# Interaction and measurement in one stage: the first half measured beside the last tile, and the late weights split in the value phase

## The chip, the cores and the metric

One NeuronCore of a Trainium2 chip runs the whole kernel in one launch. The metric is the device time of that launch in microseconds (us). The kernel uses all five engines: TensorE (PE) for matrix products and transposes, VectorE (DVE) and ScalarE (ACT) for elementwise work, GpSimd (POOL) for some elementwise work and for one of the two DMA queues, and SyncE (SP) for the other DMA queue. Each engine runs its own instructions in order; they wait for each other through semaphores.

## The reference, cut to what matters

A recommendation tower over 1024 rows: `r_x` (1024 x 2048) goes through two encoders and an attention over four nodes of 512 features, with a real and an imaginary part. What the change touches is what follows the attention:

```python
attn_r = out_r @ Wo_r.T + bo_r;  attn_i = out_i @ Wo_i.T + bo_i      # B x 4 x 512 each
R = einsum('bnd,ned->bne', attn_r, int_Wr) - einsum('bnd,ned->bne', attn_i, int_Wi)
I = einsum('bnd,ned->bne', attn_r, int_Wi) + einsum('bnd,ned->bne', attn_i, int_Wr)
phase = arctan2(Ii * Rj - Ri * Ij, Ri * Rj + Ii * Ij)                # for each pair of nodes i, j
f = cos(phase) * strength[..., None]
sup_r = einsum('bijd,bjd->bd', f, R);  sup_i = einsum('bijd,bjd->bd', f, I)
norm = sqrt(sum(sup_r ** 2 + sup_i ** 2) + 1e-08);  sup_r, sup_i = sup_r / norm, sup_i / norm
mr = sup_r @ meas_Mr.T - sup_i @ meas_Mi.T;  mi = sup_r @ meas_Mi.T + sup_i @ meas_Mr.T
amp = sqrt(mr ** 2 + mi ** 2)
z = gelu(layernorm(amp @ post_W.T + post_b) * post_g + post_be)
h = relu(concat(z, r_x) @ W_top1 + b_top1);  h = relu(h @ W_top2 + b_top2);  y = h @ W_top3
```

`strength` is looked up in four tables by the ids of each row. Everything is float32.

## The kernel before

Each float32 operand of a product is split into a high and a low part in the format fp32r, and a product is three matrix products (high x high, high x low, low x high) summed in PSUM. The high part is a copy on ACT, the low part a subtraction on DVE (in the encoder on POOL).

The kernel is a row of stages, each a block of five instruction streams, with a barrier of all engines between stages: the encoders, the scores, the value stage, the interaction stage, the measurement stage. The order of the work within a stage is written out by hand: functions named `order` say in which order the pieces stand on each engine.

**The value stage** (`value_stage`) works on 8 tiles of 128 rows. For a tile it forms values, weighs them by the attention weights and projects them (`project`, L928 to L944) in four column blocks `j` of about 5.6 us; ACT and DVE drain the projection into `a_out` (L852, L990), and SP stores it to `a_t` in two halves (`store`, L775), after `j` = 1 and after `j` = 3. SP then loads the attention states of the tile after next (`load_s`, L761). PE does not wait between tiles in this stage unless a drain is late.

**The interaction stage** (`interact_stage`) has 32 units, one per tile and node. PE forms for a unit R as two banks (`acc_r1`, `acc_r2`) and I as one (`acc_i`), 48 matrix products of 128x512. The banks are double buffered: unit `g` may start when DVE has drained unit `g` - 2 (L1209). ACT copies R and I out (L1114, L1116), DVE subtracts the second bank of R (L1283). POOL loads the input of unit `g` when PE is through with unit `g` - 2 (L1232). DVE and ACT do the interaction in 16 half tiles (`h` = 0 and 1, 256 of the 512 features). `order` (L1066) puts the units of the next tile between the three parts of a half tile: `begin`, unit `2h`, `middle`, unit `2h + 1`, `end`. `begin` on DVE is the test for zero, the cosines and the sines (L1303 to L1305); on ACT it is 12 scaled copies (L1164, L1171), and for `h` = 0 a square of the previous tile's sum ahead of them (L1145). `middle` on DVE is 8 and 4 multiply-adds and two whole-width operations; on ACT 12 more scaled copies (L1183), and for `h` = 0 the scaling of the previous tile by its norm (`normalise`, L1151). That scale is a power of -0.5 which POOL computes (`root`, L1246), in order with its loads: `root` of tile T stands right ahead of the load of unit 4T + 13. `end` is the rest of the sum on DVE, and on ACT the logarithm and exponential for the next half tile. The sum of a tile lies in `sup` (L1362) and is stored to `sup_d` by SP (L1093); DVE may write `sup` again when that store has landed (L1359).

PE is done with its 32 units before DVE and ACT have done the last two half tiles, and then has nothing to do until the measurement stage.

**The measurement stage** (`measure_stage`) loads five weights and splits them, 512 rows (four tiles) at a time loads the sums back (`sup_row`), turns them on PE (`turn_sup`, L1589, 8 tiles through two banks, with a copy on ACT L1491 and a subtraction on DVE L1700 each), measures them (`measure`, L1594, four column blocks of 48 products), and takes the amplitude on ACT and DVE (L1506 to L1521, L1707 to L1718). The layer `post`, the layer norm, gelu, the layers `top` and the last layers follow. On PE the order is turn first half, measure first half, turn second half, post of the first half, measure second half, and then the later layers in turn.

## Time and profile before

| | us |
|---|---|
| median of 3 runs (lowest, highest) | 3350.59 (3348.21, 3354.12) |
| the profiled execution's own time | 3349.66 |
| its span, first to last instruction | 3348.0 |

| engine | busy us | share of the span | instructions |
|---|---|---|---|
| PE (matrix products) | 3027.3 | 90% | 15288 |
| DVE | 1324.5 | 40% | 1853 |
| ACT | 1052.6 | 31% | 1474 |
| POOL | 1015.6 | 30% | 473 |

The mean granted clock of TensorE over the span is 0.953 of full. The span's own clock runs from 0 to 3348.0, and all times of the trace below are on it: the value stage lies between 2074 and 2574, the interaction stage between 2574 and 3120, the measurement stage from there to the end. A line of the trace's timeline gives the start, the duration, the engine, the line of the kernel, the operation, what it writes and reads, and in brackets how long the engine was idle before it and what it waited for. An engine's idle time costs nothing where another engine sets the pace.

### The profile page before, as it was taken

The numbers are of one execution on the slowest core, as the hardware profiler recorded it, in microseconds if no ns is written. First come the engines' busy times: TensorE is split into PE (matmuls) and PEld (weight loads), VectorE is DVE, ScalarE is ACT, GpSimd is POOL, SyncE is SP. The second block draws the span as 40 slices with busy tenths as digits, with TensorE's granted clock in tenths as the row PEclk, the third lists the DMA queues.
The fourth block names the chain that finished last, engine by engine and source line by source line (L and its number), as shares of the span: only waits on it lengthen the run. The fifth ranks groups of instructions, "written<-read, shape, count | busy, mean of one in ns | idle before, by whom it ended". The sixth has DMA issues, their size and how long they took to land. (4 is left out here: it accounts for less than half of the span.)

```text
span 3348.0 us, 39061 instructions
## 1 busy us (share of the span) xinstructions
PE 3027.3 (90%) x15288; PEld 2482.5 (74%) x15288; DVE 1324.5 (40%) x1853; ACT 1052.6 (31%) x1474; POOL 1015.6 (30%) x473
## 2 busy tenths in 40 slices
PE   7999999998999999998899996999997888783587
PEld 6878788786878878886788885888886766662465
DVE  1113433202013343300566665343432478778432
ACT  2113222212112222211332323232322365556321
POOL 3444444443444444443333331231321400000000
PEclk9999999999999999999999998899998989986798
DMA  3333233433332223333211102233334322220300
GB/s 139 110 100 98 97 101 106 163 122 108 113 100 97 94 94 116 114 113 126 106 40 39 40 14 79 71 108 115 115 109 146 126 81 82 76 82 25 129 0 13
DMA packets 112271, 310.45 MB, mean 93 GB/s; under 512 B 15634, under 2 KB 49426, under 8 KB 101140
## 3 DMA queue, kind: packets, MB, share of 16 engines
q1 hardware_dynamic: 106516, 275.12, 24.1%
q0 software_dynamic: 5632, 33.62, 3.0%
q8 instruction: 85, 1.39, 0.2%
q14 instruction: 38, 0.31, 0.0%
HBM read 251.55 MB, written 57.15 MB: 92 GB/s over the span
## 5 line engine op out<-in xcount | busy, mean ns | idle before, releaser
L227 POOL TENSOR_TENSOR w_lo<-raw,w_hi 128x1024 fp32r<-128x1024 f32 x272 | 659.4, 2425 | 898.6 <-ACT w_hi L195 898.6
L195 ACT ACTIVATE w_hi<-raw 128x1024 fp32r<-128x1024 f32 x272 | 288.5, 1061 | 1155.4 <-PE acc L261 1145.1
L259 PE MATMUL acc<-w_hi,a_hi 128*128 128x512 f32 x1152 | 457.1, 397 | 44.8 <-POOL w_lo L227 35.2
L260 PE MATMUL acc<-w_lo,a_hi 128*128 128x512 f32 x1152 | 450.6, 391 | 0.0
L261 PE MATMUL acc<-w_hi,a_lo 128*128 128x512 f32 x1152 | 450.4, 391 | 0.0
L259 PEld LDWEIGHTS acc<-w_hi,a_hi 128*128 128x128 f32 x1152 | 217.4, 189 | 100.9 <-issue 35.6
L261 PEld LDWEIGHTS acc<-w_hi,a_lo 128*128 128x128 f32 x1152 | 217.4, 189 | 46.5
L260 PEld LDWEIGHTS acc<-w_lo,a_hi 128*128 128x128 f32 x1152 | 217.6, 189 | 43.2
L557 PE MATMUL qk_acc<-s_hi,qk_hi 128*128 128x512 f32 x512 | 205.0, 400 | 23.2 <-POOL s_lo L524 19.7
L259 PE MATMUL acc<-b_hi,w_hi 128*128 128x512 f32 x512 | 203.2, 397 | 1.6 <-DVE hid_i L335 1.6
L259 PE MATMUL acc<-a_hi,w_hi 128*128 128x512 f32 x512 | 200.0, 391 | 3.2 <-POOL w_lo L227 3.2
L559 PE MATMUL qk_acc<-s_hi,qk_lo 128*128 128x512 f32 x512 | 202.8, 396 | 0.0
L558 PE MATMUL qk_acc<-s_lo,qk_hi 128*128 128x512 f32 x512 | 201.2, 393 | 0.0
L1222 PE MATMUL acc_r<-int_hi,a_in_sb 128*128 128x512 f32 x256 | 114.8, 448 | 94.9 <-DVE ri_rows L1283 72.2
L261 PE MATMUL acc<-a_hi,w_lo 128*128 128x512 f32 x512 | 199.9, 390 | 0.0
L260 PE MATMUL acc<-a_lo,w_hi 128*128 128x512 f32 x512 | 199.7, 390 | 0.0
L261 PE MATMUL acc<-b_hi,w_lo 128*128 128x512 f32 x512 | 199.7, 390 | 0.0
L260 PE MATMUL acc<-b_lo,w_hi 128*128 128x512 f32 x512 | 199.6, 390 | 0.0
L529 POOL TENSOR_SCALAR k_buf<-k_buf 128x1024 fp32r<-128x1024 f32 x32 | 88.7, 2772 | 302.1 <-DVE k_buf L594 302.1
L876 POOL TENSOR_TENSOR blk_hi<-wc_hi,mask 128x1024 fp32r<-128x1024 f32 x32 | 65.4, 2044 | 340.1 <-PE pv_acc L915 260.6
L339 DVE TENSOR_SCALAR hid_i<-acc,b_cols_sb 128x512 f32 (+1 forms) x32 | 22.0, 746 | 331.4 <-PE acc L261 331.4
L297 DVE TENSOR_SCALAR normed<-hid_i,mv,rstd 128x128 f32 (+1 forms) x128 | 98.2, 830 | 136.1 <-PE turn L272 133.8
(256 smaller groups left out, 6389.3 us busy)
## 6 DMA issues: line engine op xcount, KB each, us to landing
raw<-enc_w SPq DMA_DIRECT2D x272, 512.0 KB, 3.5
s_raw<-s_t SPq DMA_DIRECT2D x32, 1024.0 KB, 7.5
a_t<-a_out SPq DMA_DIRECT2D x64, 512.0 KB, 4.4
a_in_sb<-a_t POOLq DMA_DIRECT2D x32, 1024.0 KB, 5.1
hid_r<-x_t SPq DMA_DIRECT2D x8, 1024.0 KB, 8.5
s_t<-hid_r SPq DMA_DIRECT2D x32, 256.0 KB, 3.7
s_t<-hid_i SPq DMA_DIRECT2D x32, 256.0 KB, 3.8
ri_rows<-int_w SPq DMA_DIRECT2D x8, 1024.0 KB, 5.3
```

The source lines that it names most:

```text
L195: act.activation(w_hi[:, u % 2], raw[:, u % 2], ACT.Copy).then_inc(w_hi_done, 1)
L227: pool.tensor_tensor(w_lo[:, u % 2], raw[:, u % 2], w_hi[:, u % 2], ALU.subtract).then_inc(raw_free, 1)
L259: pe.matmul(acc[t][:, :], s_hi, m_hi, start=(k == 0), stop=False)
L260: pe.matmul(acc[t][:, :], s_hi, m_lo, start=False, stop=False)
L261: mm = pe.matmul(acc[t][:, :], s_lo, m_hi, start=False, stop=(k == KT - 1))
L297: dve.tensor_scalar(normed[:, t, :], hid[turn_enc][:, t, bass.ds(c * 512 + jj * P, P)], mv[:, t, 0:1], rstd[:, t:t + 1], ALU.subtract, ALU ...
L529: pool.tensor_scalar(k_buf[:, u % 2, :, 2], k_buf[:, u % 2, :, 0].bitcast(F32), -1.0, None, ALU.mult).then_inc(neg_done, 1)
L557: pe.matmul(out, x_hi, y_hi, start=(k == 0), stop=False)
L558: pe.matmul(out, x_hi, y_lo, start=False, stop=False)
L559: mm = pe.matmul(out, x_lo, y_hi, start=False, stop=(k == DK - 1))
L876: ins = pool.tensor_tensor(blk[:, g % 2].rearrange("p h (n b) -> p h n b", n=N), x.unsqueeze(3).broadcast_to([P, HEADS, N, G]), mask.unsqu ...
L1222: pe.matmul(bank[:, :], s_hi, m_hi, start=start, stop=False)
```

## The change

Four things change.

The interaction and the measurement stage become one, `final_stage`, without a barrier between them. Both use the same PSUM banks (`acc_a`, `acc_b`, `acc_c` and two for turning). In SBUF the arrays of the measurement lie in the places of the interaction's: the weights of node 0 give way to `meas_hi` and `meas_lo`, those of node 1 to `post` and `top1`, those of node 2 to `top2` and the amplitudes, those of node 3 to `sup_hi` and `sup_lo`, the two input buffers to `sup_row`.

The five late weights are split in the value stage: nine pieces of 128x1024, each loaded by SP, copied by ACT, subtracted by DVE, and stored by SP as a high and a low part to `late_w` in device memory. Pieces 0 to 7 stand behind column blocks `j` = 1 and `j` = 3 of tiles 1 to 4, piece 8 behind `j` = 1 of tile 5. There is one buffer, so the load of a piece waits until both stores of the piece before it have landed. POOL loads the split weights (9 x 2 x 512 KB) in the final stage when PE is through with the last tile's units.

In the interaction the functions are cut anew for all tiles: `middle` becomes `cosine` and `sine`, unit `2h` stands between these, and unit `2h + 1` behind `sine`, which now has the sums that were at the start of `end`. On ACT the square of the previous tile moves behind the 12 scaled copies of `begin`, and the scaling by the norm between the squares and the logarithm of `end`. On POOL `root` of tile T moves one load ahead, to the load of unit 4T + 12.

In the last tile, where there are no further units, the measurement of the first half stands beside the interaction: `beside(0, 0)` is the turning of its 8 tiles, `beside(1, 0)` and `beside(1, 1)` are the first two amplitudes. On PE the layer `post` of the first half now stands ahead of the turning of the second half, and so it does on DVE. The eighth tile of sums is turned from `sup` itself, without a store and a load.

```diff
+    def piece_at(tile, j):
+
+        return (tile - 1) * HALVES + j // 2 if tile > 0 and j % 2 == 1 else PIECES
+
...
+            def load_piece(i):
+                if i > 0:
+                    sp.wait_ge(piece_stored, 32 * i)
+                sp.dma_start(piece[:, 1, :].bitcast(F32), piece_src(i)).then_inc(piece_in, 16)
+
+            def store_piece(i):
+                sp.wait_ge(piece_lo, i + 1)
+                for c in range(2):
+                    sp.dma_start(dram["late_w"][c, :, i * PIECE:(i + 1) * PIECE], piece[:, c, :].bitcast(F32)
+                                 ).then_inc(piece_stored, 16)
...
                 for half in range(HALVES):
+                    i = piece_at(tile, half * 2 + 1)
+                    if i < PIECES:
+                        load_piece(i)
                     store(tile, half)
+                    if i < PIECES:
+                        store_piece(i)
             for half in range(HALVES):
                 sp.wait_ge(a_stored[half], 64 * TILES)
+            sp.wait_ge(piece_stored, 32 * PIECES)
...
+                    i = piece_at(tile, j)
+                    if i < PIECES:
+                        act.wait_ge(piece_in, 16 * i + 16)
+                        act.activation(piece[:, 0, :], piece[:, 1, :].bitcast(F32), ACT.Copy).then_inc(piece_hi, 1)
...
+                    i = piece_at(tile, j)
+                    if i < PIECES:
+                        dve.wait_ge(piece_hi, i + 1)
+                        dve.tensor_tensor(piece[:, 1, :], piece[:, 1, :].bitcast(F32), piece[:, 0, :].bitcast(F32),
+                                          ALU.subtract).then_inc(piece_lo, 1)
...
-def interact_stage(nc, ctx, dram, consts):
+def final_stage(nc, ctx, dram, consts):
...
-    def order(unit, begin, middle, end):
+    def order(unit, begin, cosine, sine, end, beside):
 
         for n in range(N):
             unit(0, n)
         for tile in range(TILES):
             for h in range(2):
                 begin(tile, h)
-                if tile + 1 < TILES:
+                if tile == LAST:
+                    beside(h, 0)
+                cosine(tile, h)
+                if tile < LAST:
                     unit(tile + 1, 2 * h)
-                middle(tile, h)
-                if tile + 1 < TILES:
+                sine(tile, h)
+                if tile < LAST:
                     unit(tile + 1, 2 * h + 1)
+                else:
+                    beside(h, 1)
                 end(tile, h)
...
-            for tile in range(TILES):
-                sp.wait_ge(sup_ready, tile + 1)
-                sp.dma_start(dram["sup_d"][tile], sup[:, :, :]).then_inc(sup_stored, 16)
-            sp.wait_ge(sup_stored, 16 * TILES)
+            for tile in range(LAST - 1):
+                store(tile)
+
+            sp.wait_ge(sup_stored, 16 * TPH)
+            sp.wait_ge(i_done, UNITS_ALL - 1)
+            load_sup(0, (0, 1))
+            sp.wait_ge(i_done, UNITS_ALL)
+            load_sup(0, (2, 3))
+            store(LAST - 1)
+            sp.wait_ge(turned, TURN["sup", 1])
+            sp.wait_ge(sup_stored, 16 * LAST)
+            load_sup(1, (0, 1, 2))
+            sp.wait_ge(red_done, 4 * TILES)
+            sp.dma_start(topx[:, :, :], dram["top_x"][0]).then_inc(topx_in, 16)
+
+            sp.wait_ge(row_out, ROW["top", 0] + TPH)
...
-                    invert(0, 0)
-                if h == 0 and tile > 0:
-                    square(tile - 1)
+                    invert_squares(0, 0)
+                    invert_root(0, 0)
                 act.wait_ge(zero_done, v + 1)
                 act.wait_ge(weighted, 2 * v)
...
-            def middle(tile, h):
+            def cosine(tile, h):
+                if h == 0 and tile > 0:
+                    square(tile - 1)
+
...
+            def end(tile, h):
+                later = (tile, 1) if h == 0 else (tile + 1, 0)
+                if later[0] < TILES:
+                    invert_squares(*later)
                 if h == 0 and tile > 0:
                     normalise(tile - 1)
-
-            def end(tile, h):
-                if h == 0:
-                    invert(tile, 1)
-                elif tile + 1 < TILES:
-                    invert(tile + 1, 0)
+                if later[0] < TILES:
+                    invert_root(*later)
...
+            def amplitude(half, j):
+                s = j % 2
+                u = half * DK + j
+                act.wait_ge(b_done, u + 1)
+                if u >= 2:
+                    act.wait_ge(amp_lo_done, u - 1)
+                act.activation(mr[:, s, :], acc_b[s][:, :], ACT.Copy).then_inc(b_out, 1)
+                act.wait_ge(c_done, u + 1)
+                act.activation(mi[:, s, :], acc_c[s][:, :], ACT.Square).then_inc(mi_done, 1)
+                act.wait_ge(mr_done, u + 1)
+                act.activation(mr[:, s, :], mr[:, s, :], ACT.Square).then_inc(mr_squared, 1)
+                act.wait_ge(mag_summed, u + 1)
+                act.activation(mr[:, s, :], mr[:, s, :], ACT.Sqrt).then_inc(amp_done, 1)
+                act.wait_ge(amp_done, u + 1)
...
+            def beside(h, step):
+                if (h, step) == (0, 0):
+                    sup_high(0)
+                if h == 1:
+                    amplitude(0, step)
...
-            order(unit, begin, middle, end)
-            square(TILES - 1)
-            normalise(TILES - 1)
+            order(unit, begin, cosine, sine, end, beside)
+            square(LAST)
+            act.wait_ge(cols_in, 64)
+            amplitude(0, 2)
+            normalise(LAST)
+            amplitude(0, 3)
+            sup_high(1)
+            for j in range(DK):
+                amplitude(1, j)
+            for half in range(NHALF):
...
+            for g in range(UNITS_ALL):
+                rotate(g)
+            turn_sup(0)
+            for j in range(DK):
+                measure(0, j)
+            post(0)
+            turn_sup(1)
+            for j in range(DK):
+                measure(1, j)
...
+            def load_late(i, count, dsts, arrived):
+
+                for c, dst in enumerate(dsts):
+                    pool.dma_start(dst, dram["late_w"][c, :, i * PIECE:(i + count) * PIECE]).then_inc(arrived, 16)
...
             for g in range(2 + TILES // 2, UNITS_ALL):
-                if g % N == 1 and g // N >= 3:
+                if g % N == 0 and g // N >= 3:
                     root(g // N - 3)
                 load(g)
-            for tile in range(TILES - 3, TILES):
-                root(tile)
+
+            pool.wait_ge(i_done, UNITS_ALL - N + 1)
+            load_late(0, 4, [w[:, :, :, :].rearrange("p w k f -> p (w k f)") for w in (meas_hi, meas_lo)], meas_in)
+            root(LAST - 2)
+            pool.wait_ge(i_done, UNITS_ALL - N + 2)
+            load_late(4, 2, [w[:, :, :].rearrange("p k f -> p (k f)") for w in (post_hi, post_lo)], post_in)
+            load_late(6, 2, [w[:, :, :].rearrange("p k f -> p (k f)") for w in (top1_hi, top1_lo)], top1_in)
+            pool.wait_ge(i_done, UNITS_ALL - N + 3)
+            load_late(8, 1, [w[:, :, :].rearrange("p k f -> p (k f)") for w in (top2_hi, top2_lo)], top2_in)
+            root(LAST - 1)
+            root(LAST)
...
+            split(0)
+            order(unit, begin, cosine, sine, end, beside)
+            squared_norm(LAST)
             dve.wait_ge(cols_in, 64)
-            amplitude(0)
+            amplitude(0, 2)
+            amplitude(0, 3)
+            post(0)
             sup_low(1)
-            post(0)
-            amplitude(1)
+            for j in range(DK):
+                amplitude(1, j)
...
-            interact_stage(nc, stage, dram, consts)
-        with ExitStack() as stage:
-            measure_stage(nc, stage, dram, consts)
+            final_stage(nc, stage, dram, consts)
...
+            "late_w": (2, P, PIECES * PIECE),
```

On DVE a half tile with `h` = 0 of the interaction stood so (tile 2; `ri_rows<-ri_rows,acc_r` is the drain of a unit):

```order
L1303 TENSOR_SCALAR zero<-inv 128x1024
L1304 TENSOR_TENSOR cos<-ri_rows,inv 128x1024
L1305 TENSOR_TENSOR sin<-ri_rows,inv 128x1024
L1283 TENSOR_TENSOR ri_rows<-ri_rows,acc_r 128x512
L1317 SCALAR_TENSOR_TENSOR tsum<-zero,strength,tsum 128x256 x8
L1292 TENSOR_REDUCE norm<-im 128x1
L1295 TENSOR_SCALAR norm<-norm 128x1
L1322 TENSOR_TENSOR psum<-psum,term 128x1024
L1327 SCALAR_TENSOR_TENSOR psum<-cos,strength,psum 128x256 x4
L1330 TENSOR_TENSOR psum<-cos,psum 128x1024
L1333 TENSOR_TENSOR tsum<-tsum,psum 128x1024
L1283 TENSOR_TENSOR ri_rows<-ri_rows,acc_r 128x512
```

and stands so now (the drain reads `f_acc_b`):

```order
L1655 TENSOR_TENSOR sin<-ri_rows,inv 128x1024
L1667 SCALAR_TENSOR_TENSOR tsum<-zero,strength,tsum 128x256 x8
L1670 TENSOR_TENSOR psum<-psum,term 128x1024
L1675 SCALAR_TENSOR_TENSOR psum<-cos,strength,psum 128x256 x4
L1642 TENSOR_REDUCE norm<-im 128x1
L1645 TENSOR_SCALAR norm<-norm 128x1
L1633 TENSOR_TENSOR ri_rows<-ri_rows,f_acc_b 128x512
L1683 TENSOR_TENSOR psum<-cos,psum 128x1024
L1686 TENSOR_TENSOR tsum<-tsum,psum 128x1024
L1691 TENSOR_TENSOR qsum<-qsum,zero 128x1024
L1691 TENSOR_TENSOR qsum<-qsum,term 128x1024
L1633 TENSOR_TENSOR ri_rows<-ri_rows,f_acc_b 128x512
```

The first drain moved behind 13 multiply-adds and additions and the norm, the second behind two more additions.

On ACT the same half tile, with `sup<-sup,norm` for the scaling of the previous tile, was

```order
L1145 ACTIVATE im<-sup 128x1024
L1164 ACTIVATE tsum<-zero,strength 128x256 x4
L1171 ACTIVATE psum<-cos,strength 128x256 x4
L1171 ACTIVATE term<-cos,strength 128x256 x4
L1114 ACTIVATE ri_rows<-acc_r 128x512
L1116 ACTIVATE ri_rows<-acc_i 128x512
L1183 ACTIVATE qsum<-sin,strength 128x256 x4
L1183 ACTIVATE zero<-sin,strength 128x256 x4
L1183 ACTIVATE term<-sin,strength 128x256 x4
L1151 ACTIVATE sup<-sup,norm 128x1024
L1114 ACTIVATE ri_rows<-acc_r 128x512
L1116 ACTIVATE ri_rows<-acc_i 128x512
```

and is now

```order
L1282 ACTIVATE im<-sup 128x1024
L1248 ACTIVATE ri_rows<-f_acc_a 128x512
L1250 ACTIVATE ri_rows<-f_acc_c 128x512
L1323 ACTIVATE qsum<-sin,strength 128x256 x4
L1323 ACTIVATE zero<-sin,strength 128x256 x4
L1323 ACTIVATE term<-sin,strength 128x256 x4
L1248 ACTIVATE ri_rows<-f_acc_a 128x512
L1250 ACTIVATE ri_rows<-f_acc_c 128x512
L1263 ACTIVATE inv<-ri_rows 128x1024
L1269 ACTIVATE im<-ri_rows 128x1024
L1288 ACTIVATE sup<-sup,norm 128x1024
```

The square comes after the 12 scaled copies, and the scaling after the second drain and the two squares of the next half tile.

In the value stage SP's queue, which had only the eight stores between two tiles' loads, has this for each of tiles 1 to 4 (the first two pieces are shown; `late_w<-piece` are the stores of a high and a low part):

```order
L777 DMA piece<-meas_w 128x1024
L808 DMA a_t<-a_out 128x4x256 x4
L782 DMA late_w<-piece 128x1024 x2
L777 DMA piece<-meas_w 128x1024
L808 DMA a_t<-a_out 128x4x256 x4
L782 DMA late_w<-piece 128x1024 x2
L794 DMA s_raw<-s_t 128x2048 x2
```

The second piece's load stands behind the first one's stores and waits for them to land, and the loads of the next states stand behind the second one's stores.

## Rows read from the trace of the kernel before

**Rows 1.** Waits of PE from 2440 on: total, times, longest, in us.

```profile
PE m_turn L1578 <- DMA sup_row<-sup_d: 85.2, 1, 85.2
PE acc_r L1222 <- DVE ri_rows L1283: 72.2, 18, 7.1
```

**Rows 2.** Two neighbouring half tiles: length, busy time by engine, granted clock, DMA share.

```profile
2743.80:2770.40 26.60, 22.73 (x94) 18.31 (x93) 22.74 (x32) 16.33 (x32) 1.11 (x2) 0.94 0.24 79
2770.40:2803.20 32.80, 25.59 (x106) 20.38 (x105) 24.16 (x35) 18.43 (x34) 1.62 (x3) 0.95 0.23 81
```

**Rows 3.** Timeline of DVE in these half tiles: the drains of units.

```profile
2750.28 0.69 DVE L1283 TENSOR_TENSOR ri_rows<-ri_rows,acc_r 128x512 f32<-128x512 f32 x1 [3.54 <-ACT ri_rows L1114]
...
2777.25 0.69 DVE L1283 TENSOR_TENSOR ri_rows<-ri_rows,acc_r 128x512 f32<-128x512 f32 x1 [3.89 <-ACT ri_rows L1114]
...
2792.31 0.69 DVE L1283 TENSOR_TENSOR ri_rows<-ri_rows,acc_r 128x512 f32<-128x512 f32 x1 [4.40 <-ACT ri_rows L1114]
```

**Rows 4.** Timelines of ACT and POOL in the first half tile of tile 1.

```profile
2731.26 1.15 ACT L1151 ACTIVATE sup<-sup,norm 128x1024 f32<-128x1024 f32 x1 [7.18 <-POOL norm L1246]
...
2713.64 0.53 POOL L1233 DMA_DIRECT2D a_in_sb<-a_t  x1 [10.34 <-PE acc_i L1224]
2730.08 0.53 POOL L1233 DMA_DIRECT2D a_in_sb<-a_t  x1 [15.91 <-PE acc_i L1224]
```

**Rows 5.** PE behind a wait, and windows (granted clock third from the end).

```profile
2778.04 0.47 PE L1222 MATMUL acc_r<-int_hi,a_in_sb 128*128 128x512 f32 x1 [3.32 <-DVE ri_rows L1283]
...
2779.00:2781.00 2.00, 2.00 (x10) 1.62 (x10) 1.96 (x6) 0.30 (x1) 0.00 (x0) 1.00 0.22 82
...
2794.00:2795.00 1.00, 1.00 (x4) 0.80 (x3) 0.90 (x2) 0.66 (x1) 0.00 (x0) 0.50 1.00 397
```

**Rows 6.** DVE in the last tile: starts of its two half tiles, and the end.

```profile
3068.09 0.68 DVE L1303 TENSOR_SCALAR zero<-inv 128x1024 f32<-128x1024 f32 x1
...
3091.56 0.69 DVE L1303 TENSOR_SCALAR zero<-inv 128x1024 f32<-128x1024 f32 x1
...
3112.03 0.41 DVE L1362 TENSOR_TENSOR sup<-qsum 128x256 f32<-128x256 f32 x1
```

**Rows 7.** ACT and DVE: first half turned (first, last), and first amplitude (first, last).

```profile
3130.91 0.60 ACT L1491 ACTIVATE sup_hi<-m_turn 128x512 fp32r<-128x512 f32 x1 [4.45 <-PE m_turn L1578]
...
3139.98 0.69 DVE L1700 TENSOR_TENSOR sup_lo<-m_turn,sup_hi 128x512 fp32r<-128x512 f32 x1 [0.16 <-ACT sup_hi L1491]
...
3152.74 0.58 ACT L1510 ACTIVATE mr<-m_acc_b 128x512 f32<-128x512 f32 x1
...
3156.63 1.28 ACT L1516 ACT_TABLE_LOAD   x1
...
3159.25 0.69 DVE L1717 TENSOR_TENSOR amp_lo<-mr,amp_hi 128x512 fp32r<-128x512 f32 x1 [1.84 <-ACT amp_hi L1521]
```

**Rows 8.** Chain that ended last: layer `post` of the first half, and its norm.

```profile
3198.66 0.24 PE m_acc_a L1585
...
3209.70 0.70 DVE row L1727
...
3211.89 1.02 POOL post_rstd L1570
```

**Rows 9.** Value stage, tile 1: ACT's last drain and next weighing, SP's stores, DMA.

```profile
2225.16 0.68 ACT L852 ACTIVATE a_out<-wo_acc1i,o_cols_sb 128x512 fp32r<-128x512 f32 x1
...
2232.97 1.09 ACT L841 ACTIVATE oc_hi<-pv_acc 128x512 fp32r<-128x512 f32 x2 [2.03 <-PE pv_acc L915]
...
2215.53 14.55 SPq L779 DMA_DIRECT2D a_t<-a_out  x8
...
2217.00:2219.00 2.00, 2.00 (x20) 1.59 (x18) 0.00 (x0) 0.00 (x0) 0.00 (x0) 1.00 1.00 327
```

**Rows 10.** DMA from 2440 on: KB each, median us from issue to landing.

```profile
m_raw<-top_w SPq DMA_DIRECT2D x1, 512.0 KB, 4.9
sup_d<-sup SPq DMA_DIRECT2D x8, 512.0 KB, 4.3
```

More of the change, by code:

```diff
@@ L35 @@
 EPS = 1e-5
+PIECES = 9
+PIECE = 1024
 TINY = 1e-37
@@ L1083, in _, with store, load_sup @@
         def _(sp):
+            def store(tile):
+                sp.wait_ge(sup_ready, tile + 1)
+                sp.dma_start(dram["sup_d"][tile], sup[:, :, :]).then_inc(sup_stored, 16)
+            def load_sup(half, tiles):
+                for t in tiles:
+                    sp.dma_start(sup_row[:, t], dram["sup_d"][half * TPH + t]).then_inc(sup_in[half], 16)
             sp.dma_start(raw_w(0), dram["int_w"][0]).then_inc(w_in[0], 16)
@@ new lines, in measure @@
+                s = j % 2
+                u = half * DK + j
+                if j == 0:
+                    pe.wait_ge(lo_done, TURN["sup", half] + 2 * DK + 2)
+                if u == 0:
+                    pe.wait_ge(meas_in, 32)
+                    pe.wait_ge(r_out, UNITS_ALL + 2)
+                    pe.wait_ge(i_out, UNITS_ALL)
+                if u >= 2:
+                    pe.wait_ge(b_out, u - 1)
+                product(acc_b[s][:, :], meas(1, 1), b_done)
+                if half > 0 and j < 2:
+                    pe.wait_ge(row_out, ROW["post", 0] + TPH)
+                elif u >= 2:
+                    pe.wait_ge(mr_done, u - 1)
@@ new lines, in unit, with add_squares @@
+            def unit(tile, n):
+                g = tile * N + n
+                if tile == 0 and n < N - 1:
+                    split(n + 1)
+                dve.wait_ge(r1_out, g + 1)
+                dve.wait_ge(r2_done, g + 1)
+                r = ri_rows[:, tile % 2, 0, n, :]
+                dve.tensor_tensor(r, r, acc_b[n % 2][:, :], ALU.subtract).then_inc(r_out, 1)
+            def add_squares(tile, h):
+                v = tile * 2 + h
+                dve.wait_ge(squared, 2 * v + 2)
+                dve.tensor_tensor(inv, inv, im2, ALU.add).then_inc(summed, 1)
@@ new lines, in sine @@
+            def sine(tile, h):
+                v = tile * 2 + h
+                dve.wait_ge(p_steps, 5 * v + 5)
+                dve.tensor_tensor(psum, cos, psum, ALU.mult).then_inc(d_steps, 1)
+                dve.wait_ge(d_steps, 3 * v + 1)
+                dve.wait_ge(t_steps, 8 * v + 8)
+                dve.tensor_tensor(tsum, tsum, psum, ALU.add).then_inc(d_steps, 1)
+                for m, place in ((1, zero), (2, term)):
+                    dve.wait_ge(q_terms, 12 * v + 4 * m + 4)
+                    if m == 2:
+                        dve.wait_ge(q_steps, 3 * v + 1)
+                    dve.tensor_tensor(qsum, qsum, place, ALU.add).then_inc(q_steps, 1)
```

603 lines of the change are left out of this document (248 added, 355 removed).

## The prediction

> **What bounds the kernel now.** I read the waits of PE first. From 2440 on PE waits once for 85.2 us, for the sums to be loaded back, and 18 times, 72.2 us in all, for DVE to drain a unit of the interaction [rows 1]. So in this last quarter PE follows DVE and ACT, and I read these two next. Two neighbouring half tiles last 26.6 and 32.8 us, in which DVE is busy for 22.7 and 24.2 us, PE for 22.7 and 25.6 [rows 2]. DVE's timeline has the rest of it: it idles 3.54 us ahead of the first drain of an `h` = 1 half, and 3.89 and 4.40 us ahead of the two drains of an `h` = 0 half, each time for ACT's copy [rows 3]. Without these waits the halves are 26.6 - 3.54 = 23.1 and 32.8 - 8.29 = 24.5 us: DVE's own work sets this. ACT is late at the first drain because its copy stands behind 12 scaled copies, and at the second because of the scaling by the norm, for which it waits on POOL (7.18 us in tile 1); POOL's power stands behind a load that waits for PE to finish a unit [rows 4]. PE itself needs 10.34 + 0.53 = 10.9 us for a unit that follows another without a wait [rows 4], so 21.8 us for the two of a half tile, less than DVE's.
>
> **The interaction loop.** The change puts the first drain behind 13 more DVE operations and the second behind two more. Counted from the start of an `h` = 1 half: DVE is through with `begin` at 2.9 (2750.28 - 3.54 - 2743.80), and ACT starts its copy of the drained bank at about 5.9 (2750.28 less 0.58, less 2743.80) [rows 2, 3]. DVE now comes to that drain only when the eight and four multiply-adds and one addition are done, at about 9.2, so the 3.54 us of idle go; in an `h` = 0 half ACT has one square more (1.0 us) ahead of the copy, and is still first. The second drain comes at about 15 on DVE; ACT, with 12 more copies of 0.4 us, is there at 12 to 13. POOL's power for the norm is asked for at about 10.5 and stands now behind a load that is free when PE ends a unit at about 9; ACT wants it only at 15.6. Nothing of the 8.29 us is left by this count. What is next late: ACT's two squares for the next half end about 0.3 us before DVE adds them, PE has 1.5 to 3 us of slack in each half, and the store of the sums (4.3 us from issue to landing [rows 10]) is issued at about 17 and wanted at 23.7. So DVE's work is the bound. There are 14 halves with units, 8 of the first kind (two of tile 0) and 6 of the second: 8 x 3.54 + 6 x 8.29 = 78 us saved; tile 1 lost more, some 2 us. I take 79. From above: nothing of DVE's work is removed, so 82 is the most. From below: if PE is slowed behind each short wait it needs 13.5 + 10.9 us for a pair (the 13.5 is its unit after a wait, drained at 2716.6 by DVE and ended at 2730.1 [rows 4]), 24.4 against 23.8, a loss of 8. PE's remaining waits are under 3 us; behind one of 3.32 us the granted clock was still full (2.4 GHz), behind the next, for the drain at 2792.31, it was half (1.2 GHz) [rows 3, 5]. I take no loss.
>
> **The last tile and the measurement.** I lay the new order along the start of the last tile's first half (before: 3068.09), in us from there.
> - To 2.9 `begin`. ACT is free for the turned tiles at 5.9. Eight tiles turned, copied and subtracted took 3130.91 to 3140.67, 9.8 us [rows 7], and DVE and ACT do it before they go on: 15.7.
> - The rest of the half is 3091.56 - 3068.09 - 2.9 = 20.6 us [rows 6]: 36.3.
> - Second half: ACT is free at 42.2. The first amplitude lasted 3152.74 to 3159.94, of which some 0.8 is a wait for PE, so 6.4 with the 1.28 of its table load [rows 7]: 48.6. The rest of the half is 3112.44 - 3091.56 - 2.9 = 18.0: 66.6. The second amplitude stands in it as a chain between both engines, 6.4 less the table load and the two copies that ACT can do early, 4.2: 70.8.
> - The last norm takes 2.6, the third and fourth amplitudes 4.2 each and one copy: 82.
> - PE has done its four column blocks by 69 (each waits for an amplitude two before), so `post` starts at 82. It lasted 11.0 us at full clock (3198.66 to 3209.70 [rows 8]); after 13 us of idle PE starts at half clock, which I put at 2 us more (13.5 - 10.9 = 2.6 is what a unit lost behind a wait [rows 4]): 95.
> - DVE ends the norm of these rows 5.2 us later (POOL's power ends at 3212.91, four operations of about 0.5 follow [rows 8]): 100. The second half is turned only then, another 8 to 10 us: 109, and 2 us for the clock again.
>
> So the second measurement starts at about 111 against 3209.6 - 3068.1 = 141.5: 31 us saved. PE's 85.2 us of waiting do not all go, since the turned tiles and amplitudes now sit on DVE's and ACT's path inside the last tile. What follows, to 3348.0, has the same order. The late weights, 9.4 MB, start when PE is through with unit 29, some 38 us before my zero, and at 327 GB/s [rows 9] take 29 us; the four MB of `meas` are there before 15.7. Bounds: 24 (every added chain 20% longer) to 38 (no clock loss, turning at its best).
>
> **The value stage.** A piece adds one ACT and one DVE operation of 128x1024, about 1.0 and 1.1 us. Behind `j` = 1 both engines idle there, and the piece has long been loaded: nothing. Behind `j` = 3 the load must first wait for the stores of the piece before. SP's stores start at 2215.53; 2.1 MB of `a_t` and 1.05 MB of pieces at 327 GB/s take 9.6 us, landing some 2.7 later (4.3 less the 1.6 that 512 KB take), 2227.9, and the load 4.9 more [rows 9, 10]: 2232.8. ACT has been waiting since 2225.8, 7 us, with the next values' copy queued behind it, and PE needs that copy's other half at 2233.0, when it has ended the next weighing [rows 9]. With copy and subtraction of the piece and of the values, DVE has it at 2235.4: PE loses 2.4 us. Four such places (tiles 1 to 4): 10 us. Bounds: 2 (the stores land 2 us sooner) and 20 (landings 1 us later and half clock behind each wait). The states of the tile after next are asked for some 5 us later, and land about when ACT wants them.
>
> **Sum**, against the profiled execution's 3349.7 (its span is 3348.0, its own time 0.9 below the median of the runs): 3349.7 - 79 - 31 + 10 = 3249.7, and as a median 3250.
>
> **Rivals.**
> - The loop's waits only change place: DVE waits as long for ACT's squares or for the store of the sums as it did for the copy. For it speaks the slack of 0.3 us; against it, that ACT is busy for only 16.3 to 18.4 us of a half [rows 2]. At 3.5 us per half, 14 x 3.5 = 49: 3299.
> - The late weights hold up the store of tile 5's sums, which DVE needs before it writes the next. The stream runs from 13 to 42 in tile 6's first half; the store is issued at 17, wanted at 23.7. If it landed only behind the stream, at 44.7, DVE would lose 21: 3271. Against it: they are on different queues, and stores of sums landed after 4.3 us beside unit loads. The Trainium skill ("DMA: Bandwidth & Descriptors", section "Queues, rings and completion order") says that each DMA engine takes its queue rows in turn, a packet at a time; by that rule the store is not queued behind the stream but shares with it, its 0.5 MB cost some us more and this rival keeps a few of its 21. No row here shows a stream of 9 MB on POOL's queue.
> - The last tile hides nothing: the turned tiles and amplitudes, as links between DVE, ACT and PE, take as much as they took alone. Then the 31 us are missing: 3281.
> - Slower than before: the round trip over device memory at `j` = 3. It decides from (100 + 7) / 4 = 27 us at each of four places on top of the 2.4. The longest that SP's queue could make of it is its whole contents there, 4.2 + 1.6 + 2.1 MB, 24 us, and as much again if the states come late too: 4 x 48 = 192, 3440. The first alone isn't enough.
> - The change doesn't do what it says, as DVE and ACT have no room beside the last tile and the loop's order brings nothing: then only the stall and the barrier are left, within 0.2% of before.
>
> **How the numbers follow.** The forecast has 0.74, with its own range 3238 to 3264; the moved waits 0.07, the late weights 0.09, nothing hidden 0.06, slower 0.02, no effect 0.02. What can be told from no change here is about 0.2%, 7 us. Faster by more: 0.96, within: 0.02, slower: 0.02. The range 3236 to 3284 takes in the forecast's bounds (79 - 8, 31 - 7 and 10 + 10 together give 3275), the late weights and the missing overlap.
>
> **What would show it.** In the profile after: half tiles of 23.1 and 24.5 us, with next to no idle of DVE ahead of L1633; ACT's L1288 without a wait on POOL; the second measurement's start 110 us behind the last tile's; in the value stage four waits of PE of 2 to 3 us for `val_lo`, and ACT waiting about 7 us for `piece`. The prediction is wrong if DVE waits in the loop for the squares or the stored sums, if PE's clock falls in each half, or if POOL is stuck in issuing the late weights while a norm waits for its power.

## The result

Four runs of the changed kernel gave a median of 3235.3 us (3234.5 to 3237.6), beside 3349.4 (3344.9 to 3354.1) for four of the kernel before: the ratio is 0.966, with a 95% interval of 0.9644 to 0.9677. In a second comparison it was 0.9658 (0.9645 to 0.9671). The forecast was 3250 with a range of 3236 to 3284: the direction and most of the size were right, but the saving was 114 us instead of 100, and the time lies just under the range.

The page of the changed kernel: span, then busy time, share and instructions of each engine, then the granted clock and the GB/s moved, both in 40 slices of the span.

```profile
span 3232.7 us, 39101 instructions
PE 3000.6 (93%) x15288; PEld 2468.3 (76%) x15288; DVE 1316.6 (41%) x1857; ACT 1049.3 (32%) x1478; POOL 1022.0 (32%) x480
...
PEclk9999999999999999999899999899999899999898
...
GB/s 144 111 100 98 94 89 122 144 137 110 113 102 98 94 97 104 104 124 121 166 41 41 30 48 6 108 68 137 167 187 118 128 164 85 105 100 206 39 1 13
```

PE issues as many matrix products as before and is busy for 27 us less, because more of them run at full clock (mean granted clock 0.966 of full, before 0.953). The rest of the saving is idle time. The waits of PE in the changed kernel from 2440 on (total, times, longest) answer to [rows 1]:

```profile
PE f_acc_a L1425 <- issue: 20.5, 12, 2.8
...
PE f_turn L1419 <- DVE sup_lo L1721: 19.4, 6, 12.2
PE f_acc_a L1425 <- DVE amp_lo L1737: 13.4, 1, 13.4
PE f_acc_a L1425 <- DVE ri_rows L1633: 10.7, 1, 10.7
PE f_turn L1419 <- DMA sup_row<-sup_d: 10.3, 1, 10.3
```

The 85.2 us for the loaded sums became 10.3. Of the 18 waits for a drained unit, 72.2 us, the profile names only one now, 10.7 us in the loop's first half tile. But nine of the 12 stretches that it names "issue" lie in the loop and end 0.1 us behind a drain by DVE (0.7 to 2.1 us each, 13.2 us in all), so PE still waits there for DVE, only for a shorter time. New are a 13.4 us wait ahead of the layer `post`, for the last amplitude, and most of the 19.4 us around the turned tiles (6.8 us before).

**Where the 115 us of the profiled executions went.** The value stage is measured from SP's first store to POOL's first load of the next stage, first in the kernel before, then in the changed one (start, duration, engine, line, operation, idle time ahead of it):

```profile
2159.23 4.04 SPq L779 DMA_DIRECT2D a_t<-a_out  x4
2574.47 0.78 POOL L1233 DMA_DIRECT2D a_in_sb<-a_t  x1 [47.74 <-POOLq L752]
...
2160.26 4.13 SPq L808 DMA_DIRECT2D a_t<-a_out  x4
2575.83 0.79 POOL L1569 DMA_DIRECT2D a_in_sb<-a_t  x1 [47.66 <-POOLq L770]
```

Four further marks cut both spans in pieces. Before: first half tile of the loop 2655.79, last tile 3068.09 [rows 6], second measurement 3209.50, end 3348.0. These are the marks in the changed kernel, DVE's in the first three rows and PE's first matrix product of the second measurement in the last:

```profile
2658.46 0.69 DVE L1653 TENSOR_SCALAR zero<-inv 128x1024 f32<-128x1024 f32 x1 [2.31 <-ACT inv L1276]
...
2988.97 0.69 DVE L1653 TENSOR_SCALAR zero<-inv 128x1024 f32<-128x1024 f32 x1
...
3024.37 0.69 DVE L1653 TENSOR_SCALAR zero<-inv 128x1024 f32<-128x1024 f32 x1
...
3096.68 0.50 PE L1425 MATMUL f_acc_b<-sup_hi,meas_hi 128*128 128x512 f32 x1 [1.50 <-DVE sup_lo L1721]
```

| piece | before | after | difference | forecast |
|---|---|---|---|---|
| value stage (first store to POOL's first load of the next stage) | 415.2 | 415.6 | +0.3 | +10 |
| around it, to the first half tile | 2240.6 | 2242.9 | +2.3 | 0 |
| loop up to the last tile | 412.3 | 330.5 | -81.8 | -79 |
| last tile and measurement, to the second measurement | 141.4 | 107.7 | -33.7 | -31 |
| from there to the end | 138.5 | 136.0 | -2.5 | 0 |
| sum | 3348.0 | 3232.7 | -115.3 | -100 |

So 10 of the missing 15 us are the value stage's term; the loop, the last tile and the tail brought 2.5 to 2.8 us each more than forecast, and 2.3 us went the other way. Differences of 2 us in the first two rows are scatter: in a second execution of the changed kernel (after_again) the value stage took 417.5 us and the first half tile started at 2652.76.

**The loop.** Two neighbouring half tiles as in [rows 2] (length, busy time of PE, PEld, DVE, ACT, POOL, clock, DMA share, GB/s), and DVE's drains in them as in [rows 3]:

```profile
2728.14:2750.92 22.78, 22.03 (x98) 17.93 (x97) 22.54 (x32) 16.23 (x32) 1.06 (x2) 1.00 0.30 96
2750.92:2775.05 24.13, 22.04 (x91) 17.71 (x90) 23.86 (x34) 18.10 (x34) 1.08 (x2) 0.93 0.30 107
...
2737.19 0.68 DVE L1633 TENSOR_TENSOR ri_rows<-ri_rows,f_acc_b 128x512 f32<-128x512 f32 x1
...
2761.32 0.69 DVE L1633 TENSOR_TENSOR ri_rows<-ri_rows,f_acc_b 128x512 f32<-128x512 f32 x1
2766.78 0.68 DVE L1633 TENSOR_TENSOR ri_rows<-ri_rows,f_acc_b 128x512 f32<-128x512 f32 x1
...
2762.11 0.47 PE L1425 MATMUL f_acc_a<-int_w,a_in_sb 128*128 128x512 f32 x1 [2.09 <-issue]
```

No drain has an idle time in brackets, and DVE is busy for all but some 0.25 us of each half tile: it is the bound. PE starts its next unit at 2762.11, just behind DVE's drain (2761.32 and 0.69 us). These halves are 22.8 and 24.1 us, 0.3 to 0.4 less than forecast; only tile 6 has a longer one (27.65 us), in which DVE waits 3.45 us for the stored sums.

**The value stage.** The place behind `j` = 3 of tile 1, the same as in [rows 9]: SP's issues, then ACT's copy of the piece with its wait, DVE's two subtractions, and the first matrix product that needs the second of them.

```profile
2216.58 3.56 SPq L808 DMA_DIRECT2D a_t<-a_out  x4
2220.18 2.55 SPq L782 DMA_DIRECT2D late_w<-piece  x2
2226.77 0.33 SPq L777 DMA_DIRECT2D piece<-meas_w  x1
...
2230.84 1.06 ACT L892 ACTIVATE piece<-piece 128x1024 fp32r<-128x1024 f32 x1 [3.95 <-DMA piece<-meas_w]
...
2231.94 1.23 DVE L1036 TENSOR_TENSOR piece<-piece 128x1024 fp32r<-128x1024 f32 x1 [4.18 <-ACT piece L892]
2233.08 1.28 DVE L1010 TENSOR_TENSOR val_lo<-v_acc,val_hi 128x512 fp32r<-128x512 f32 x2
...
2233.84 0.47 PE L937 MATMUL v_acc<-wv_hi,s_hi 128*128 128x512 f32 x1
```

ACT does wait for the piece, but 4.0 us and not 7. The first `val_lo` of the pair ends at about 2233.8 (2233.08 and the 0.69 us that one takes), and PE, coming from the weighing, starts at 2233.84 with no wait: the margin is under a tenth of a microsecond. In the other three places PE's product starts 0.5 us behind this `val_lo`, waits 0.18 us for it, and starts 0.7 us behind it. Everything here is 1.05 us later than in the kernel before (SP's stores at 2216.58 instead of 2215.53), so the forecast's own marks read 2229.0 for the landed stores, 2233.9 for the loaded piece and 2236.5 for `val_lo`. Measured were 2226.8, 2230.8 and 2233.8.

### The profile page after: what moved, and what is told of

Read it like the earlier page. It is cut to its first block and busy times, and to the rows that moved or that the text cites. A ratio compares the mean times of both kernels' runs of the same rounds, so it can differ in the third digit from the quotient of the medians.

```text
span 3232.7 us, 39101 instructions
## 1 busy us (share of the span) xinstructions
PE 3000.6 (93%) x15288; PEld 2468.3 (76%) x15288; DVE 1316.6 (41%) x1857; ACT 1049.3 (32%) x1478; POOL 1022.0 (32%) x480
## 5 line engine op out<-in xcount | busy, mean ns | idle before, releaser
L299 DVE TENSOR_SCALAR normed<-hid_i,mv,rstd 128x128 f32 (+1 forms) x128 | 98.2, 832 | 136.0 <-PE turn L274 133.8
L337 DVE TENSOR_TENSOR hid_r<-acc,bias 128x512 f32 (+1 forms) x32 | 21.7, 679 | 316.5 <-PE acc L263 316.5
```

Source lines behind the costliest of these rows:

```text
L299: dve.tensor_scalar(normed[:, t, :], hid[turn_enc][:, t, bass.ds(c * 512 + jj * P, P)], mv[:, t, 0:1], rstd[:, t:t + 1], ALU.subtract, ALU ...
```

## The experiments

All are edits of the changed kernel, run beside the kernel before. Ratios are to that kernel; the first run is the changed kernel itself.

**after_again**

> The changed kernel once more, beside the others: 3235, 0.966 of the kernel before.

Measured: 3233.2 us, ratio 0.9658 (0.9645 to 0.9671). Its profiled execution had a span of 3226.7, and already its last tile started 6 us sooner (2983.00 instead of 2988.97); executions of one kernel differ by that much, so pieces are compared from mark to mark.

### Does anything hang on the round trip of a piece?

The theory: the chain of the forecast is right (stores, load, ACT, DVE, PE), only its durations were too long, so that the real chain just fits. The rival: ACT and DVE have several us to spare there.

**trip_longer1 and trip_longer2**: the piece behind `j` = 3 is loaded once or twice more, one load after the other (`range(1)` in the first).

```diff
+                if i % 2 == 1:
+                    for r in range(2):
+                        sp.dma_start(piece[:, 1, :].bitcast(F32), piece_src(i)).then_inc(piece_pre, 16)
+                        sp.wait_ge(piece_pre, 16 * (i // 2 * 2 + r + 1))
                 sp.dma_start(piece[:, 1, :].bitcast(F32), piece_src(i)).then_inc(piece_in, 16)
```

> Behind j = 3 each piece is loaded twice, the second load issued when the first has landed, so the copy of the piece starts about 3.7 us later at each of four places. Theory: the round trip costs nothing in the changed kernel because it ends about 1 us before PE needs the values behind it, not because nothing hangs on it. Then PE waits 2.5 to 3 us at each of four places, 11 us in all: 3246. Rival (ACT and DVE have several us to spare there, so the forecast's chain of waits was wrong and not only a duration in it): no PE wait, 3235.

> As with one more load, now with two, about 7.4 us later at each of four places. Theory (slack of 1 us): PE waits about 6.5 us at each, 26 us in all, 3261; more if the clock falls behind such a wait. Rival (several us to spare): 3235 to 3245.

Measured: 3257.3 us (0.9734, 0.9721 to 0.9747) and 3270.2 us (0.9765, 0.9752 to 0.9779), 24 and 37 us above the changed kernel. The same place in trip_longer1: ACT's copy, PE's next product, and two windows behind it (third number from the end: granted clock).

```profile
2228.39 1.06 ACT L897 ACTIVATE piece<-piece 128x1024 fp32r<-128x1024 f32 x1 [7.92 <-DMA piece<-meas_w]
...
2231.36 0.80 PE L942 MATMUL v_acc<-wv_hi,s_hi 128*128 128x512 f32 x1 [3.80 <-DVE val_lo L1015]
...
2231.40:2233.40 2.00, 2.00 (x5) 1.63 (x6) 1.69 (x3) 0.00 (x0) 1.13 (x1) 0.50 1.11 404
...
2238.00:2240.00 2.00, 2.00 (x11) 1.65 (x10) 0.20 (x1) 0.00 (x0) 0.00 (x0) 1.00 0.95 373
```

ACT's wait is 7.92 instead of 4.14 us in the same place of after_again, 3.8 more, and PE, which had no wait there, waits 3.80: nothing was to spare. PE lost 17.1 us in four such waits. Behind this one it ran at half clock (1.2 GHz) until about 2237, and this lost clock is, by subtraction, the rest of the 24. The rival falls. My 11 us were too few, since I had assumed 1 us of margin and no loss of clock.

**j3_pieces_out**: the pieces behind `j` = 3 are neither loaded nor split; the piece before them is stored again in their place, so half of the late weights are wrong. ACT and DVE leave out the same pieces, and SP's wait for a piece becomes `sp.wait_ge(piece_lo, i // 2 + 1)`.

```diff
-                    if i < PIECES:
+                    if i < PIECES and i % 2 == 0:
                         load_piece(i)
```

> The pieces behind j = 3 are neither loaded nor split; the piece before is stored in their place (so half of the late weights are wrong). The round trip is gone and the stores are as many. Theory (the pieces cost nothing): 3235, and ACT has no wait for a piece. Rival (the value stage is as long as before by chance: the pieces cost some 10 us and something else in the stage became shorter): 3225.

Measured: 3234.9 us (0.9662, 0.9649 to 0.9675), the same as with them, and no wait of ACT for a piece is left. The value stage took 414.9 us, against 415.6 and 417.5 in the two profiled executions with the pieces. So in these executions the pieces behind `j` = 3 cost 3 us at most, and no chance gain elsewhere hides the forecast's 10. With the two runs above: next to no cost where ACT waits 3.3 to 4.5 us, about 6 us per place at 6.9 to 8.2, about 9 at 10.1 to 12.0.

### What the loop's gain consists of

**unit_early**: the first drain ahead of the cosine part again.

```diff
-                cosine(tile, h)
                 if tile < LAST:
                     unit(tile + 1, 2 * h)
+                cosine(tile, h)
                 sine(tile, h)
```

> In the loop the first drain of a half tile stands again ahead of DVE's and ACT's cosine part; the rest as in the changed kernel. Theory: the loop gained because DVE no longer stands idle ahead of the drain; that idle time (3.54 us in 8 halves, 3.89 in 6) comes back: 52 us, 3287. Rival (the gain came from the norm's moves, and DVE waits for ACT's squares instead once one wait is gone): under 15 us, 3240 to 3250. Second rival (PE, now later served, falls to half clock in each half as well): over 80 us.

Measured: 3281.7 us (0.9806, 0.9789 to 0.9822), 48.6 more. DVE waits in all 14 halves of the loop, 3.55 us on average (total, times, longest), where the expectation had 3.54 in eight and 3.89 in six:

```profile
DVE ri_rows L1633 <- ACT ri_rows L1248: 49.7, 14, 3.6
```

**norm_pool_early**: ACT's `normalise` back ahead of the two squares, POOL's power back behind the load.

```diff
-                if g % N == 0 and g // N >= 3:
+                if g % N == 1 and g // N >= 3:
                     root(g // N - 3)
```

(and `normalise(tile - 1)` stands at the end of `sine` instead of in `end`)

> ACT's scaling by the norm stands again ahead of the two squares, and POOL's power one load later; the rest as in the changed kernel. Theory: only the wait ahead of the second drain of an h = 0 half comes back, 4.40 us in 6 tiles: 26 us, 3261. Rival (DVE comes to the second drain 1 to 2 us later in the new order, so part of the wait stays hidden): 12 to 20 us. Rival (ACT's wait for POOL is hidden altogether by the later drain): 3235.

Measured: 3280.5 us (0.9799, 0.9783 to 0.9816), 47 more, and not 26. DVE's waits for ACT's copy in the whole loop, then one second drain of an `h` = 0 half (tile 1), ACT's scaling, and POOL's load and power:

```profile
DVE ri_rows L1633 <- ACT ri_rows L1248: 48.8, 5, 10.4
...
2725.80 0.69 DVE L1633 TENSOR_TENSOR ri_rows<-ri_rows,f_acc_b 128x512 f32<-128x512 f32 x1 [9.84 <-ACT ri_rows L1248]
...
2724.13 1.15 ACT L1288 ACTIVATE sup<-sup,norm 128x1024 f32<-128x1024 f32 x1 [11.38 <-POOL norm L1582]
...
2722.96 0.53 POOL L1569 DMA_DIRECT2D a_in_sb<-a_t  x1 [11.41 <-PE f_acc_c L1427]
2723.51 0.59 POOL L1582 TENSOR_TENSOR norm<-norm,neg_half 128x1 f32<-128x1 f32 x1
```

The expectation took 4.40 us from one half tile [rows 3] and counted six. That was the shortest wait of its kind. In the kernel before, the second drain of tiles 1 to 5 waited 6.36, 4.40, 6.41, 6.00 and 5.99 us (29.2 in all), and that of tile 6 not at all. This is tile 1 there:

```profile
2732.92 0.69 DVE L1283 TENSOR_TENSOR ri_rows<-ri_rows,acc_r 128x512 f32<-128x512 f32 x1 [6.36 <-ACT ri_rows L1114]
```

Here the same five waits are 9.5 to 10.4 us. In the new order DVE drains the first unit of the half 10.4 us after its start (2710.41 less 2700.04), PE ends the next unit only behind that, and POOL's load stands before the power until then. In tile 1 the second drain comes 1.9 us later in the half than it did in the kernel before, and DVE, without its wait at the first drain, is there 1.6 us sooner; together these make 9.84 out of 6.36. The later drain has made POOL's place more costly than it was: the two moves belong together, and their separate losses (48.6 and 47) add up to more than the 82 that both brought.

**norm_early and root_late** split this in two: only ACT's scaling at its old place, and only POOL's power at its old place.

> Only ACT's scaling by the norm stands again ahead of the two squares; POOL's power keeps its new place ahead of the load. Theory (POOL's place in its queue is what costs in norm_pool_early, where POOL's power stood behind a load that waited 11 us for PE): the power is there 11 us from the half's start, ACT wants it at 13, no wait: 3233 to 3235, perhaps 2 less since the sums are stored sooner. Rival (ACT's place costs by itself): 3245 or more.

> Only POOL's power stands again behind the next unit's load; ACT's scaling keeps its new place behind the squares. Theory: in norm_pool_early the power ended 24 us after the half's start; with the scaling, logarithm and exponential behind it (3.5 us) the next half starts at 27.6 instead of 24.1: 3.5 us in 6 tiles, 21 us, 3255. Rival (ACT's new place hides POOL's): 3235. Rival (as long as in norm_pool_early): 3280.

Measured: norm_early 3231.4 us (0.9652, 0.964 to 0.9665), no difference that these runs can tell from the changed kernel. root_late 3265.0 us (0.9748, 0.9736 to 0.9761), 30 more by the ratios. So POOL's place in its queue is what counts, and ACT's counts only together with it. root_late cost more than my 21 us, for a reason that I had left out:

```profile
2723.80 1.15 ACT L1288 ACTIVATE sup<-sup,norm 128x1024 f32<-128x1024 f32 x1 [8.51 <-POOL norm L1582]
...
2724.98 0.33 SPq L1188 DMA_DIRECT2D sup_d<-sup  x1
...
2729.25 0.42 DVE L1716 TENSOR_TENSOR sup<-psum 128x256 f32<-128x256 f32 x1 [6.00 <-DMA sup_d<-sup]
```

The store of the scaled sums, issued at 2724.98, lands 4.3 us later, and DVE waits for it before it writes the next sums (34.4 us in 6 tiles, where the changed kernel has 3.4 in one); the logarithm and the exponential are done by then.

### The last tile

**nothing_beside**: the turned tiles and the two amplitudes stand behind the last tile on ACT and DVE.

```diff
-                if tile == LAST:
-                    beside(h, 0)
...
-                else:
-                    beside(h, 1)
                 end(tile, h)
+        for h in range(2):
+            for step in range(2):
+                beside(h, step)
```

> The turned tiles and the first two amplitudes of the first half stand behind the last tile's loop instead of beside it; the weights come early as in the changed kernel, and the barrier is gone. Theory: the last tile ends at 44 us from its start, the turned tiles at 54, PE's four column blocks of 11 us at 98, and post(0) starts at 102 instead of 80: 22 us more, 3257; the other 10 or so of what the last tile and the measurement gained belong to the barrier and to the weights that were split there. Rival, as my sum read it (the whole gain of 31 to 34 us is the overlap): 3268.

Measured: 3251.9 us (0.9714, 0.9698 to 0.973), 19 more. PE's first measurement, the layer `post` and the second measurement in it, where the last tile starts at 2982.59:

```profile
3034.86 0.79 PE L1424 MATMUL f_acc_b<-sup_hi,meas_hi 128*128 128x512 f32 x1 [1.42 <-DVE sup_lo L1720]
...
3085.66 0.77 PE L1424 MATMUL f_acc_a<-post_hi,amp_hi 128*128 128x512 f32 x1 [4.09 <-issue]
...
3112.50 0.79 PE L1424 MATMUL f_acc_b<-sup_hi,meas_hi 128*128 128x512 f32 x1 [1.41 <-DVE sup_lo L1720]
```

These are 52.3, 103.1 and 129.9 us behind the last tile's start; in the changed kernel the second measurement comes at 107.7, in the kernel before at 141.4. So of the 33.7 us some 22 are overlap, and 12 are there without it; what else the change did between these marks is to have the weights ready, to take away the boundary between two stages, to turn the eighth tile of sums without a store and a load, and to put `post` ahead of the turning, which works the other way (see turns_first). No run separates these. My sum did not separate them from the overlap either, yet held both.

**turns_first**: the second half is turned ahead of `post` of the first half, as in the kernel before; the same exchange on DVE.

```diff
-            post(0)
             turn_sup(1)
+            post(0)
             for j in range(DK):
                 measure(1, j)
```

> PE, ACT and DVE turn the second half's tiles ahead of post(0), in the order of the kernel before, instead of behind it. Theory: the turning then starts while PE waits for the last amplitudes, and post(0) and the second measurement follow each other without the wait for DVE's norm: the second measurement starts some 6 us sooner, 3229. Rival (the turned tiles only change place with post and PE waits as long): 3235.

Measured: 3220.7 us (0.9622, 0.9606 to 0.9638), 12 us less than the changed kernel by the ratios; in the profiled executions, from the last tile's start to the end, 235.5 instead of 243.7. These 8.2 us are what the marks show; the intervals of the two ratios leave room for 8 as for 12. DVE's last amplitude and PE's second measurement, here behind a last tile that starts at 2983.82:

```profile
3063.55 0.69 DVE L1737 TENSOR_TENSOR amp_lo<-mr,amp_hi 128x512 fp32r<-128x512 f32 x1 [1.36 <-ACT amp_hi L1361]
...
3083.77 0.39 PE L1425 MATMUL f_acc_b<-sup_hi,meas_hi 128*128 128x512 f32 x1
```

The second measurement starts at 99.95 instead of 107.7, directly behind `post`, at full clock and with no wait. In the changed kernel DVE's norm of the first half's rows stands between `post` and the turned tiles, and PE idles:

```profile
3088.49 0.90 PE L1419 MATMUL f_turn<-ident,sup_row 128*128 128x128 f32 x3 [4.90 <-DVE sup_lo L1721]
```

This part of the change works against it; undone, it gives a kernel that beats both.

**late_weights_later and turns_and_weights**: `root(LAST - 1)` on POOL stands ahead of the loads of `post`, `top1` and `top2`, so that 5.2 of the 9.4 MB come in the last tile; once alone, once with turns_first.

> The weights of post, top1 and top2 (half of the late stream) are asked for after POOL's power in the last tile instead of in tile 6; meas comes as before. Theory: DVE's wait of 3.4 us for the stored sums in tile 6 comes from that stream; it goes, 3231. Rival (the store lands late beside meas' 4 MB or the loads of the sums): the wait stays, 3234.

> turns_first and late_weights_later together: the second half turned ahead of post(0), and the second half of the late stream in the last tile. If both gains stand by themselves, 3221 - 3 = 3218, 0.9615 of the kernel before. Rival (the late stream now lands beside the loads of the second half's sums, which are wanted sooner here): 3221 or more.

Measured: 3232.6 us (0.9652, 0.964 to 0.9665) and 3220.1 us (0.962, 0.9607 to 0.9632): no difference to after_again, nor to turns_first. DVE's wait in tile 6, first in the changed kernel, whose store was issued at 2955.16, then in late_weights_later:

```profile
2965.51 0.42 DVE L1716 TENSOR_TENSOR sup<-psum 128x256 f32<-128x256 f32 x1 [3.45 <-DMA sup_d<-sup]
```

```profile
2960.45 0.43 DVE L1716 TENSOR_TENSOR sup<-psum 128x256 f32<-128x256 f32 x1 [3.11 <-DMA sup_d<-sup]
```

The wait stays almost as long, so the second part of the stream isn't its cause. What is left are the 4.2 MB of `meas` and the loads of the first half's sums. No run separates these, but the traces speak for `meas`. SP issued the loads of the sums 5.8 us behind the store in both runs, when a store that takes 4.3 us would have landed. And the store landed at 2965.5 and 2960.5, within 1 us of the second part of `meas` (`meas_lo`, 2965.2 and 2961.3).

## Why the prediction was wrong, step by step

- **The value stage (+10, measured +0.3) is the step that failed.** The mechanism was as described: the load waits for the stores, ACT for the load, and the next values' copy stands behind it. The durations were too long. I put the stores' landing 12.4 us behind SP's first issue (9.6 us of data and 2.7 for the landing) and the load at 4.9. From issue to release the stores took 10.2 us (2216.58 to 2226.77), in which these windows of the changed kernel show 284 and 339 GB/s, together the whole 3.15 MB; the load took 4.1.

```profile
2216.60:2222.00 5.40, 5.40 (x50) 4.34 (x48) 2.42 (x3) 1.30 (x3) 0.00 (x0) 1.00 0.86 284
2222.00:2226.80 4.80, 4.80 (x38) 3.61 (x35) 0.67 (x2) 1.18 (x2) 0.00 (x0) 1.00 0.92 339
```

  So 2.2 us of the error are the 2.7 of landing added behind a stream that had its landing nearly within its time, and 0.8 the load, for which I took the time of another kind of load [rows 10]. `val_lo` came 2.7 us ahead of the forecast's mark, which is more than the 2.4 us that PE was to lose in each place. Nothing in the change makes the chain end so close to PE's need; that it just fits is luck. The bound "2 (the stores land 2 us sooner)" had this case nearly in it and stopped short of nothing.
- **The loop (-79, measured -81.8).** The mechanism was right: DVE is the bound, both kinds of idle time are gone, and unit_early and norm_pool_early bring them back. That the sum came out so near was partly luck. Eight halves went from 26.6 to 22.8 us, 30.7 us in all (forecast 28.3). The `h` = 0 halves of tiles 1 to 5 had been 34.7, 32.8, 34.8, 34.4 and 34.4 us and became 24.1: 50.4 us. The forecast took the 8.29 us of the second of these, the shortest, for six halves (49.7, and 1 for tile 1). The sixth, in tile 6, had no wait at its second drain in the kernel before and was 28.3 us long; with the new wait of 3.45 us it is 27.65, and it gave 0.6. Too little in four tiles and too much in one nearly cancel.
- **The last tile (-31, measured -33.7).** Behind the last tile's start: turned tiles 15.4 (15.7), second half 35.4 (36.3), last amplitude 80.2 (82), `post` starts 80.3 and ends on PE 93.8 (95), second measurement 107.7 (109 and 2). PE did start `post` at half clock after 13.4 us of idle; the steps were each 1 to 2 us long, and the clock's extra 2 us at the end were not needed.
- **The tail (0, measured -2.5)** I had left out of the sum; which part of it is shorter stays open.
- **The range** did not reach the time because I did not let the terms' own bounds meet: 82 for the loop, 38 for the last tile and 2 for the stall give 3231.7, and I wrote 3236. With 0.3 in place of 10 for the value stage the sum would have been 3240.
- **Rivals.** Moved waits: none of DVE but the one in tile 6. The late weights: the store of tile 5's sums landed after 10.3 us (2955.16 to 2965.5) instead of 4.3, in a stretch that moved 397 to 405 GB/s, and cost 3.45 of the rival's 21 us. It did not stand behind the whole stream, parts of which landed as late as 2978.9. The Trainium skill ("DMA: Bandwidth & Descriptors", section "Queues, rings and completion order") says that a DMA engine takes its queue rows in turn. By that rule the store shares and lands late by a few us, and the trace agrees: 6.0 us. The slower end, a round trip of 27 us, was never near, but the mechanism behind it was real: two more loads cost 37 us.
- Of what was to show it, the halves (but for tile 6), ACT's scaling without a wait, and the second measurement at 110 (107.7) came true; the four waits of PE for `val_lo` and ACT's 7 us did not. Of the signs that it is wrong one came once: DVE's wait for the stored sums in tile 6.

## What to carry to other kernels

A wait put before a chain is free until it reaches the chain's last consumer. Then it can cost more than its length, since PE can lose clock behind it (here 17.1 us of waits cost 24). Work out both the margin and its error, and where they are alike, let the range hold "nothing". Before a saving is multiplied, look at every repetition of the stretch that it was read from: here the row taken for six half tiles was the shortest of five, and the sixth had no such wait. When one engine's drain is moved later, look again at every queue that waits for the unit behind it: POOL's power behind its load cost DVE 4.4 to 6.4 us per tile before, and 9.5 to 10.4 with the later drain. Work that fills an idle stretch should be the work whose inputs are there: turning the second half fitted ahead of `post`, not behind it.

## What the hardware showed that I had not expected

- After a wait of 3.8 us in the value stage PE ran at half clock for some 5.6 us (windows at 0.50), where in the loop before a wait of 3.32 us had cost no clock [rows 5]. Per place, one more load (PE's wait 4.3 us on average) cost 6 us and two more (7.0 us) cost 9.
- The stores of 3.15 MB behind `j` = 1 were all released 10.2 us after the first issue, 309 GB/s with their latency counted in, while one store of 0.5 MB beside the weights' stream took 10.3 us by itself (4.3 is its median elsewhere [rows 10]).
